# Scores as 32-row float32 products at the head's own rows, and feed-forward weights used in float32 as loaded

### What is the reference?

```python
h = (emb[x] @ W + b) * sqrt(512)                  # 256 tokens a core, 75 -> 512
xn = layernorm(h)
q, k, v = xn @ Wq.T, xn @ Wk.T, xn @ Wv.T         # 16 heads, two halves of 16 for q and k, 32 for v
p1, p2 = softmax(q1 @ k1.T * s), softmax(q2 @ k2.T * s)   # 256 x 256 for each head
attn = p1 @ v - lambda_full * (p2 @ v)
attn = rmsnorm(attn) * subln * (1 - lambda_init)  # over each head's 32
h = h + attn @ Wo.T
xq = round_to_int8_steps(layernorm(h))            # steps of max|x| / 127 of each token
x1, x3 = split(xq @ w13.T)                        # 512 -> 2 x 1408
inner = rmsnorm(relu(x1) ** 2 * x3) * norm_w
h = h + round_to_int8_steps(inner) @ w2.T         # 1408 -> 512
```

### What does the change do?

The stacking over DRAM is gone. ScalarE copies the q of a chunk into `q_all`; VectorE writes k twice into `k_split`, each time with one half of every head's rows multiplied by zero. A score product is float32, has the 32 rows of its head (rows 0, 32, 64 or 96 on), and writes the same 512 columns. w13 and w2 are used in float32 as loaded; their splits are gone, and each feed-forward product runs once, in float32. All loads of w13, wo, norm_w and w2 are issued at the front. Projections 2 and 3 move into pairs 1 and 3, v moves one pair forward. The extra products that keep TensorE busy in some pairs are 8 of 128 bf16 columns in place of 4 of 256 float32r columns.

```diff
-KEEP_UPS = 4
+KEEP_UPS = 8
...
-    jobs += [("QK", 0), ("LM", 0), ("QK", 1), ("FS", 0), ("FS", 1), ("QK", 2), ("FS", 2), ("FS", 3), ("QK", 3), ("LM", 1)]
-    jobs += [("FL", n) for n in range(4)]
+    jobs += [("QK", 0), ("LM", 0), ("QK", 1), ("LM", 1)]
...
-        0: [("V", (0, 0))], 1: [("V", (0, 1)), ("V", (1, 0))], 2: [("V", (1, 1))], 6: [("FS", 4), ("FS", 5), ("FL", 4)],
...
+        0: [("V", (0, 0)), ("V", (0, 1))], 1: [("QK", 2), ("V", (1, 0))], 2: [("V", (1, 1))], 3: [("QK", 3)], 6: [],
...
+            sp.dma_start(wo[:, :, :], wo_t.rearrange("(k p) e -> p k e", p=P)).then_inc(w_in[3], 16)
+            for n in range(2, 2 * NC):
+                load_w13(n)
             sp.dma_start(norm_b[:, :], norm_w.partition_broadcast(P)).then_inc(norm_in, 16)
-
-            sp.wait_ge(qk_done, 2 * NCH)
-            sp.wait_ge(v_done, TT)
             for n in range(len(W2_PIECES)):
                 load_w2(n)
...
+                    activation(q_all[:, n, :], b[0][:, 0:T], ACT.Copy, scale=HD ** -0.5).then_inc(q_all_ok, 1)
...
+            dve.wait_ge(ident_ok, 1)
+            vec.tensor_reduce(half_mask[:, :], ident[:, :].rearrange("p (b a s) -> p a b s", b=P // VD, a=2), AX.XY, ALU.add).then_inc(masked, 1)
...
+                    for a in range(2):
+                        vec.tensor_scalar(k_split[:, n, a, :], b[1][:, 0:T], half_mask[:, a:a + 1], None, ALU.mult).then_inc(k_split_ok, 1)
...
-                    matmul(b[0][:, :], q_stack[0:SR, hd, :], k_stack[0:SR, hd, :], start=True, stop=True).then_inc(scored, 1)
+                    c, rows = hd // HC, slice(hd % HC * VD, (hd % HC + 1) * VD)
+                    pe.wait_ge(q_all_ok, c + 1)
+                    pe.wait_ge(k_split_ok, 2 * (c + 1))
+                    matmul(b[0][:, :], q_all[rows, c, i * P:(i + 1) * P], k_split[rows, c, :, :].rearrange("p a t -> p (a t)"),
+                           start=True, stop=True).then_inc(scored, 1)
...
-                        matmul(b[0][:, NORM_W:2 * NORM_W], w13_hi[:, 0, 0:P], w13_hi[:, 0, 0:NORM_W], start=True, stop=True)
+                        matmul(b[0][:, NORM_W:NORM_W + P], ident_b[:, :], ident_b[:, :], start=True, stop=True)
...
-                        matmul(b[0][:, 0:w], q_t_of[i][:, k, :], w13_lo[:, k, cols], start=(k == 0), stop=False)
-                        last = matmul(b[0][:, 0:w], q_t_of[i][:, k, :], w13_hi[:, k, cols], start=False, stop=(k == KD - 1))
+                        last = matmul(b[0][:, 0:w], q_t_of[i][:, k, :], w13[:, k, cols], start=(k == 0), stop=(k == KD - 1))
...
-                        matmul(b[0][:, :], iq_t[:, k, :], w2_lo[:, k, :], start=(k == 0), stop=False)
-                        last = matmul(b[0][:, :], iq_t[:, k, :], w2_hi[:, k, :], start=False, stop=(k == KF - 1))
+                        last = matmul(b[0][:, :], iq_t[:, k, :], w2[:, k, :], start=(k == 0), stop=(k == KF - 1))
```

More of the change, by code:

```diff
@@ L90, in schedule @@
         jobs += end.get(t, [])
-    jobs += [("AC", (1, 0)), ("N1", (1, 1)), ("NS", (1, 1)), ("QT", 0), ("WO", (1, 0)), ("WO", (1, 1)), ("U1", (0, 0)), ("N2", (1, 1)), ("F2", 1),
[2 rows of a table removed]
+    jobs += [("AC", (1, 0)), ("N1", (1, 1)), ("NS", (1, 1)), ("QT", 0), ("WO", (1, 0)), ("WO", (1, 1)), ("U1", (0, 0)), ("N2", (1, 1)),
[2 rows of a table added]
              ("QT", 1), ("U3", (0, 2)), ("G1", (0, 2)), ("U1", (1, 0)), ("U3", (1, 0)), ("G2", (0, 1)), ("G2", (0, 2)), ("G3", (0, 1)), ("G3", (0, 2)),
@@ L125, in banks_of @@
     if kind == "QK":
-        return [(0, 4), (1, 5), (2, 3), (4, 5)][n]
+        return [(4, 5), (6, 7), (4, 5), (7, 5)][n]
     if kind == "DT":
@@ L172, in build @@
 def build(nc, ids, emb, tok_w, tok_b, wq_t, wk_t, wv_t, wo_t, lams, subln, w13_t, w2_t, norm_w, out):
-    scratch = nc.dram_tensor("qk_parts", (NCH, P, 4, T), F32, kind="Internal").ap()
     with ExitStack() as ctx:
@@ L183, in sem @@
             return ctx.enter_context(nc.semaphore(name))
[L186 to L197, removed]
+        w13 = sb("w13", [P, KD, 2 * F])
+        w2 = sb("w2", [P, KF, D])
+        (k_split, q_all), (iq, iq_t, inner_1, q_t_1) = laid(
+            [("k_split", [P, NCH, 2, T], F32), ("q_all", [P, NCH, T], F32)],
+            [("iq", [P, F], BF16), ("iq_t", [P, KF, P], F32), ("inner_1", [P, F], F32), ("q_t_1", [P, KD, P], F32)])
+        wqkv = sb("wqkv", [P, 3, KD, D])
         a_t = sb("a_t", [P, KD, P])
@@ L201, in build @@
             [("probs", [P, SLOTS, 2, T], F32), ("d_t", [P, 2, 2, TT, P], F32), ("attn", [P, H, VD], F32)])
-        (x_t, qk_parts), (inv_sum, ssq, rms, col, sum_sq, amax_3, q, relu, gated_0, q_t, _) = laid(
-            [("x_t", [P, KD, T], F32), ("qk_parts_sb", [P, 2, 4, T], F32R)],
+        (x_t,), (inv_sum, ssq, rms, col, sum_sq, amax_3, q, relu, gated_0, q_t) = laid(
+            [("x_t", [P, KD, T], F32)],
             [("inv_sum", [P, TT, H], F32), ("ssq", [P, TT, H], F32), ("rms", [P, TT, H], F32), ("ffn_col", [P, TT, 10], F32),
              ("sum_sq", [P, TT, NC], F32), ("amax_3", [P, TT, NC], F32), ("q", [P, D], BF16), ("relu", [P, 512], F32),
-             ("gated", [P, F], F32), ("q_t", [P, KD, P], F32R)])
+             ("gated", [P, F], F32), ("q_t", [P, KD, P], F32)])
         slot = probs[:, :, :, :].rearrange("p s a t -> p (s a t)")
@@ L226, in build @@
         subln_col = sb("subln_col", [P, 1])
+        half_mask = sb("half_mask", [P, 2])
         bank = [ctx.enter_context(nc.psum_tensor(f"bank{n}", [P, 512], F32)) for n in range(8)]
@@ L237, in build @@
         ident_zero, ident_ok, ident_b_ok, memsets = sem("ident_zero"), sem("ident_ok"), sem("ident_b_ok"), sem("memsets")
-        stack_zero = sem("stack_zero")
+        masked = sem("masked")
         lam_sums, lam_exp, lam_ok = sem("lam_sums"), sem("lam_exp"), sem("lam_ok")
@@ L241, in build @@
         var_ok, rstd_ok, x_ok, x_turned, x_t_ok = sem("var_ok"), sem("rstd_ok"), sem("x_ok"), sem("x_turned"), sem("x_t_ok")
-        qk_done, qk_hi_ok, qk_lo_ok = sem("qk_done"), sem("qk_hi_ok"), sem("qk_lo_ok")
-        qk_stored, stacked = [sem(f"qk_stored{c}") for c in range(NCH)], [[sem(f"stacked{i}{c}") for c in range(NCH)] for i in range(TT)]
-        first_q_stacked = sem("first_q_stacked")
+        qk_done, q_all_ok, k_split_ok = sem("qk_done"), sem("q_all_ok"), sem("k_split_ok")
         v_done, v_ok = sem("v_done"), sem("v_ok")
@@ L255, in build @@
         biased2_ok, iq_ok, iq_turned, iq_t_ok = sem("biased2_ok"), sem("iq_ok"), sem("iq_turned"), sem("iq_t_ok")
-        w13_hi_ok, w13_lo_ok, w2_hi_ok, w2_lo_ok = [sem("w13_hi_ok0"), sem("w13_hi_ok1")], sem("w13_lo_ok"), [sem("w2_hi_ok0"), sem("w2_hi_ok1")], sem("w2_lo_ok")
         down_done, y_ok, y_stored = sem("down_done"), sem("y_ok"), [sem("y_stored0"), sem("y_stored1")]
@@ L263, in w13_piece @@
             return w[:, :, (n % 2) * F + c0:(n % 2) * F + c0 + w_]
[L265 to L275, removed]
         block = ctx.enter_context(nc.Block())
@@ L293, in load_w13 @@
             def load_w13(n):
[L294 to L307, removed]
+                sp.dma_start(w13_piece(w13, n), w13_piece(w13_t.rearrange("(k p) f -> p k f", p=P), n)).then_inc(w13_in[n], 16)
@@ L309, in load_w2 @@
             def load_w2(n):
                 k0, k1 = W2_PIECES[n]
-                sp.dma_start(w2_raw[:, k0:k1, :], w2_t.rearrange("(k p) d -> p k d", p=P)[:, k0:k1, :]).then_inc(w2_in[n], 16)
+                sp.dma_start(w2[:, k0:k1, :], w2_t.rearrange("(k p) d -> p k d", p=P)[:, k0:k1, :]).then_inc(w2_in[n], 16)
             for n in range(2):
                 load_w13(n)
-            def store_parts(c):
-                sp.wait_ge(qk_lo_ok, 2 * (c + 1))
-                sp.dma_start(scratch[c], qk_parts[:, c % 2, :, :].bitcast(F32)).then_inc(qk_stored[c], 16)
@@ L376, in _ @@
                     rsqrt(col[:, n, RMS:RMS + 1], col[:, n, MS:MS + 1], 1, ms_ok, n + 1, rms2_ok)
[L377 to L390, removed]
                 elif kind == "G3" and n[0] == 0:
@@ L421, in _ @@
                     act.wait_ge(qk_done, 2 * n + 1)
[L422 to L425, removed]
-                    activation(qk_parts[:, n % 2, 1, :], b[1][:, 0:T], ACT.Copy).then_inc(qk_hi_ok, 1)
+                    activation(q_all[:, n, :], b[0][:, 0:T], ACT.Copy, scale=HD ** -0.5).then_inc(q_all_ok, 1)
                 elif kind == "V" and n[1] == 1:
@@ L495, in _ @@
                                ACT.Copy).then_inc(iq_t_ok, 1)
-                elif kind == "FS" and n % 2 == 0:
-                    act.wait_ge(w13_in[n // 2], 16)
-                    activation(w13_part(w13_hi, n), w13_part(w13_raw, n), ACT.Copy).then_inc(w13_hi_ok[0], 1)
-                elif kind == "F2" and n % 2 == 0:
-                    k0, k1 = W2_PIECES[n]
-                    act.wait_ge(w2_in[n], 16)
-                    act.wait_ge(scored, H + k1)
-                    activation(w2_hi[:, k0:k1, :], w2_raw[:, k0:k1, :], ACT.Copy).then_inc(w2_hi_ok[0], 1)
         @block.vector
@@ L510, in _ @@
```

(39 more changed lines are left out.)

### Where does the old version spend its time?

How to read it: one execution, slowest core, us unless ns; L and a number is a source line. 1 busy time by engine, 2 the same in 40 slices (tenths; PEclk the granted TensorE clock), 3 DMA queues, 4 the chain that set the end, 5 groups by cost and what they waited for, 6 DMA issues and landing times.

```text
span 168.7 us, 1931 instructions; the slowest of 8 cores (163.9 to 168.7 us)
## 1 busy us (share of the span) xinstructions
PE 133.6 (79%) x592; PEld 101.5 (60%) x592; DVE 114.8 (68%) x209; ACT 76.5 (45%) x213; POOL 61.5 (36%) x43
## 2 busy tenths in 40 slices
PE   6697899208399999796699997909959969959892
PEld 6475688105045588574566966907526858848680
DVE  4971122299852999999984999995635956997301
ACT  3022112310353999694393957604051455582500
POOL 4311000399300000579256430581921976431000
PEclk9959999975957999965555898555678999996999
DMA  2189979399766999899920000000000000000011
GB/s 37 27 232 205 340 227 354 153 199 269 172 147 135 252 310 293 196 273 231 393 92 0 6 0 0 0 0 0 0 0 4 0 0 2 0 0 0 0 66 62
DMA packets 13878, 19.73 MB, mean 117 GB/s; under 512 B 2064, under 2 KB 7312, under 8 KB 13868
## 3 DMA queue, kind: packets, MB, share of 16 engines
q1 hardware_dynamic: 13708, 19.33, 40.9%
q0 software_dynamic: 160, 0.27, 0.8%
HBM read 16.98 MB, written 2.62 MB: 116 GB/s over the span
## 4 chain that ended last, share of the span: by engine, by line
DVE 34%; PE 33%; DMA 15%; ACT 5%; issue 5%; POOL 5%; SPq 0%; DVEq 0%; ACTq 0%
DMA wqkv<-wk_t 7%; DMA qk_parts<-qk_parts_sb 6%; DVE probs L564 6%; DVE neg_max L548 5%; DVE neg_lam L544 5%; DVE attn L586 5%; PE bank L712 5%; PE bank L756 4%; PE bank L741 4%; PE bank L790 4%; DVE ratio L557 3%; PE bank L791 3%; POOL rms L364 2%; PE bank L722 2%; PE bank L728 2%
## 5 line engine op out<-in xcount | busy, mean ns | idle before, releaser
L439 ACT ACTIVATE probs<-bank,neg_max 128x256 f32<-128x256 f32 x64 | 29.6, 480 | 23.5 <-DVE neg_max L548 23.2
L384 POOL TENSOR_TENSOR w_lo<-w_raw,w_hi 128x1024 fp32r<-128x1024 f32 (+1 forms) x12 | 26.0, 2185 | 31.6 <-ACT w_hi L498 31.6
L722 PE MATMUL bank<-k_stack,q_stack 96*128 96x512 f32 x32 | 17.8, 622 | 11.8 <-DMA k_stack<-qk_parts 7.8
L548 DVE TENSOR_REDUCE neg_max<-bank 128x2 f32<-128x512 f32 x32 | 21.5, 681 | 8.1 <-PE bank L722 8.1
L741 PEld LDWEIGHTS bank<-v,d_t 128*128 128x128 f32 x128 | 20.9, 246 | 0.2 <-issue 0.2
L741 PE MATMUL bank<-v,d_t 128*128 128x32 f32 x128 | 20.5, 311 | 0.0
L774 PE MATMUL bank<-w_lo,q_t 128*128 128x512 f32 (+1 forms) x48 | 19.9, 414 | 0.0
L775 PE MATMUL bank<-w_hi,q_t 128*128 128x512 f32 (+1 forms) x48 | 18.3, 381 | 0.0
L722 PEld LDWEIGHTS bank<-k_stack,q_stack 96*128 96x128 f32 x32 | 7.1, 237 | 18.6 <-issue 10.4
L564 DVE SCALAR_TENSOR_TENSOR probs<-probs,ratio 128x256 f32<-128x256 f32 x32 | 17.6, 592 | 0.6
L728 PE MATMUL bank<-ident,probs 128*128 128x128 f32 x64 | 13.0, 336 | 5.0 <-DVE probs L564 3.9
(11 more groups left out here) (122 smaller groups left out, 222.0 us busy)
## 6 DMA issues: line engine op xcount, KB each, us to landing
w_raw<-w_t SPq DMA_DIRECT2D x4, 1024.0 KB, 11.0
w_raw<-w_t SPq DMA_DIRECT2D x5, 768.0 KB, 13.3
qk_parts<-qk_parts_sb SPq DMA_DIRECT2D x4, 512.0 KB, 6.3
k_stack<-qk_parts SPq DMA_DIRECT2D x24, 64.0 KB, 2.8
q_stack<-qk_parts SPq DMA_DIRECT2D x21, 64.0 KB, 4.1
wqkv<-wq_t SPq DMA_DIRECT2D x1, 1024.0 KB, 7.6
wqkv<-wk_t SPq DMA_DIRECT2D x1, 1024.0 KB, 11.0
wqkv<-wv_t SPq DMA_DIRECT2D x1, 1024.0 KB, 13.5
```

What stands on the lines that cost most here:

```text
L384: pool.tensor_tensor(w13_part(w13_lo, n), w13_part(w13_raw, n), w13_part(w13_hi, n).bitcast(F32), ALU.subtract).then_inc(w13_lo_ok, 1)
L439: activation(probs[:, n % SLOTS, a, :], b[0][:, a * T:(a + 1) * T], ACT.Exp, bias=neg_max[:, n, a:a + 1], accum_out=sums[:, n, a:a + 1]).t ...
L548: vec.tensor_reduce(neg_max[:, n, :], b[0][:, :].rearrange("p (a t) -> p a t", a=2), AX.X, ALU.max, negate=True).then_inc(max_ok, 1)
L722: matmul(b[0][:, :], q_stack[0:SR, hd, :], k_stack[0:SR, hd, :], start=True, stop=True).then_inc(scored, 1)
```

### How long did it take before?

| what | value |
|---|---|
| time, median of 3 runs | 169.66 us (168.98 to 171.22) |
| the profiled execution: its span on the slowest core | 168.7 us (cores: 163.9 to 168.7) |
| TensorE matmuls busy | 133.6 us (79%) |
| VectorE busy | 114.8 us (68%) |
| ScalarE busy | 76.5 us (45%) |
| GpSimd busy | 61.5 us (36%) |
| chain that ended last | VectorE 34%, TensorE 33%, DMA 15% |

### Faster or slower?

The edit cost 11.9% of the run time.

The changed kernel takes 191.09 us (median of 4 executions, 188.90 to 194.12) against 169.32 us before (4 executions, 168.50 to 171.22); the ratio is 1.119, with a 95% interval of 1.110 to 1.128. It is 12% slower. Medians here are over all executions; ratios leave out executions in a slower state that the chip shows at times.

What follows compares the result with a forecast made beforehand. Bound by the DRAM trip before the first score, then TensorE work and splits in the attention, then TensorE in the tail. Attention ending at 103 plus a 70 us tail gave 173 us, range 163 to 181.

Steps and rivals of the forecast that it cites:

- 74 us of TensorE work from 24, with some 5 us idle, ends at 103: Attention, first score to last attention-value product: full-clock TensorE work including 22 us more for scores, ending at 103 instead of 116.
- 5 us back: From attention's end to kernel end: a longer TensorE queue keeps the clock up, saving 0.12 of 42.71 us busy.
- the tail: From attention's last product to kernel end: float32 feed-forward steps add 25 and 6 us, 14 come back; 53 becomes about 70.
- the rival: Attention scores: neighbours run side by side, half of 30 us vanishes, ScalarE sets pace; ends near 94, kernel 164; chance one in four.
- The front: Before the first score: the trip over DRAM goes, so scores start near 24 us, 20 us earlier than 44.09.
- the splits' delays: After the attention's last product: delays from splitting weights go, giving back 3 us, an estimate.
- 44 us of TensorE work: Attention before the change, first row maximum to about 116: 60.06 us busy x 0.73, as work at full clock.

### Why was the prediction right and wrong?

The forecast was 173 us, slower, with a range of 163 to 181; the kernel took 191.09. The direction came out by luck: the sum that led to it had two wrong terms of opposite sign, and what made the kernel slower was not in it.

**The main cause of the 12%.** On one core in each execution TensorE's granted clock falls to 0.50 (1.2 of 2.4 GHz) near 50 us and stays there for 51 us, though by the trace TensorE is busy in every one of them. That costs 25 us: in the profiled execution the attention ends at 116.4 us on that core, core 0, and at 91.3 on its neighbour, core 1. The other cores end at a median of 162.4 us; before, the cores took 163.9 to 168.7. What makes the fall possible is the score half of the change, on top of the feed-forward half. The kernel before with the feed-forward weights alone used in float32, without their splits, took 166.87 us, a ratio of 0.986 to the kernel before, and none of its 80 cores fell. (The score half without the feed-forward half was not run.) With the scores changed too, one or more cores fall with either kind of the keep-ups, the extra products that keep TensorE busy in some pairs (4 of 32 cores with the new kind, 13 of 48 with the old), and all cores fall without them (188.35 us). None falls when the keep-ups are 2 float32 products of 256 columns in place of 8 bf16 products of 128 (168.69 us), or when each score product covers all 128 rows, which adds up four heads' scores (0 of 48, 175.55 us). The long loss begins at one place, behind the projections that were moved into the pairs: with the heavier keep-ups in two pairs there and nowhere else, no core of 32 fell, and the kernel took 167.84 us.

**The step that failed: "74 us of TensorE work from 24, with some 5 us idle, ends at 103".** It counted the work at full clock. The forecast took for granted that a TensorE without gaps keeps its clock, and even counted 5 us back for it in the tail. In the attention it had no gap, and on one core it ran at half clock for 51 us: the attention ended there at 116.4. The chance of that was given no place in the range.

**The same sum had the scores one after another, and the rival was right.** The sum gave 32 scores some 30 us. A rival that the forecast named said that neighbouring scores may run side by side and let the attention end near 94 and the kernel at 164. Two scores take 1.06 us, hence 32 take 17, against 1.80 for two with 128 rows each, and where the clock holds the attention ends at 91.3 and the core at 160.9. The Trainium skill, "TensorE: Matmul & The Clock Gate", Part 3, says that products in distinct row groups run concurrently; this trace agrees, with 1.06 us for what takes 1.80 over 128 rows. The rival's other half, that ScalarE then sets the pace, did not come out: from 50 to 80 us on that core TensorE is busy 30.00 us of 30 and ScalarE 23.87.

**The front came out, but only in part for the reason given.** The forecast had the first score wait for the trip over DRAM, and let scores start near 24 us, 20 us earlier. The first one starts at 22.85 us on core 1 and at 23.36 on core 0. The 20 us, however, are counted from the first row maximum before, at 44.09; the first score started at 38.40 there. In between VectorE stood in a product of one column, which took 9.14 us while GpSimd made split products. With the splits gone and the trip kept it took 0.15 us, and the first maximum came at 39.64. So about 4.5 of the 20 us were the splits', not the trip's.

**The tail was right.** It was to grow from 53 us to about 70, since the feed-forward products run in float32; it is 69.7 to 70.7 us. TensorE is busy 65.58 us of 70 there at clock 0.96, where it was busy 42.71 of 49 at 0.88. The 3 us that the forecast put on the splits' delays in it were not measured by themselves.

**What the splits cost stood in the sum without being named.** The sum put 44 us of TensorE work into a stretch of 73 us before and left 5 us of idle time in the new one, so it gave back 24 us of waits and slow clock, with one short sentence on the splits. With the feed-forward half alone the attention ends at 93.6 us instead of 115.8, which is 22 us earlier, though its scores start about as late as before. So the feed-forward half pays for its own tail of 17.7 us. The score half starts the scores some 13 us earlier (on the median core at 23.8 instead of 36.9) and ends the attention no earlier: the median core ends it at 91.9 us with the feed-forward half alone, and at 92.2 with both halves where the clock holds. The front's gain is spent in float32 products and in projections that moved into the pairs.

**What stays open.** The place where the clock falls lies just behind a wait of 0.5 to 0.7 us, by which a pair's second score starts later than usual, but cores that keep their clock have that wait too; which of wait and light work it is, and why it takes one core and not another, was not settled. Every fall near 50 us that a trace shows also comes while the weights are still being loaded (DMA share 0.95 from 50 to 52 us on core 0), and no run moved the loads. Nor is it known whether the 128-row scores hold the clock by their rows or by the longer time they take.

### What carries over to other kernels?

Look at all cores before the slowest one's page: seven cores at 162 us and one at 187, at clock 0.83, is another finding than eight cores at 187. A TensorE that is busy all the time is not thereby at full clock; when products become smaller (fewer rows, fewer columns), price the stage at both levels, and check the keep-up products by taking them out and by doubling them. And an engine that seems to have time to spare can hold up another one: taking the splits off GpSimd, VectorE and ScalarE ended the attention 22 us earlier, and VectorE products were up to 9 us longer while GpSimd split weights. Where a chain shows a tiny product that takes long, ask what the other engines do in that time.

### What did the runs show of the hardware that was not expected?

- The granted clock fell from 1.00 to 0.50 with TensorE busy 27.00 of the 27 us before (by records whose ends are modelled), and stayed at 0.50 through 51.00 busy us of 51; it rose during four full-width records that took 3.18 us together.
- In the changed kernel's trace the clock has two levels only, 1.2 and 2.4 GHz. The Trainium skill, "TensorE: Matmul & The Clock Gate", Part 1, gives the same two as the states one sees; this trace agrees, with 0.50 and 1.00. Other traces also show 0.81: with the float32 keep-ups throughout, the slowest core had 0.81 from 24 to 31 us, with TensorE busy in all 7.
- The same program on the same data layout lost the clock on one core and kept it on the next, 4 of 32 times.
- Float32 products of 32 rows, two records each, overlap as well: two scores start within 0.01 us of each other and their four records take 1.06 us; with 128 rows they take 1.80.
- A VectorE product of one column, 0.15 us otherwise, took 9.14 us: it started 0.13 us behind the first of four GpSimd split products in a row and ended with the last. So it was on all eight cores (9.13 to 9.15 us). A product of 0.48 us took up to 2.53 us in the same kernel, whose GpSimd was busy 61.5 us, and never over 0.485 where GpSimd was busy 21.6.
